# Layer 0's routing in four groups, weight splits moved into the cross attention, and weight loads issued in the first stage

## The chip, the cores and the metric

The kernel is one program on one core of one Trainium2 chip. The core has five engines that run their own instruction streams and meet only at semaphores: PE (TensorE, matrix multiply), DVE (VectorE), ACT (ScalarE), POOL (GpSimd) and SP (SyncE, which here only issues DMAs). The metric is the device time of one launch in microseconds, lower is better.

## The reference

The input x is 16 tiles of 128 tokens with 256 channels. Two decoder layers follow each other, and each adds three sublayers to x, each behind a layer norm:

```
x = x + L0_attn(norm(x))             # 32 heads, linear attention (relu, no softmax)
x = x + L0_xattn(norm(x), ctx, ctx)  # 16 heads, softmax over 128-token blocks, keys and values from ctx
x = x + L0_ffn(norm(x))              # 8 experts 256 -> 1024 -> 256 with gelu, best 2 of 8 per token
x = x + L1_attn(norm(x))             # causal softmax attention, 16 heads
x = x + L1_xattn(norm(x), ctx, ctx)  # softmax attention on ctx
x = x + L1_ffn(norm(x))              # 32 experts 256 -> 128 -> 256 with silu plus 8 "zero" experts, best 6 of 40
```

For layer 0's experts the reference computes, for every token, the softmax of eight router logits, takes the two largest, divides them by their sum, and adds to x the two experts' outputs with these weights.

## The kernel before

The activations stay in SBUF as `xs`, 16 tiles of 128 tokens. The work is a chain of stages; each stage is a block in which all five engines run, and no engine passes the end of a block before all have reached it. A "group" is four tiles, a "half" is two.

1. **Start.** SP issues four loads of x and thirteen loads of weights (`into`, L2559), POOL writes constants.
2. **Linear attention** (`linear_attention`). PE waits for all thirteen weight loads (semaphore `weights`), POOL too, before it computes the first group's norm. SP first clears `sent_rows`, the DRAM buffer for routed rows (5.9 MB, L1447), loads the bias `b1` of the experts (L1449), then loads "pieces" of the expert weights. The weights are 64 pieces of 128x512 fp32, eight per expert, in the experts' order. POOL turns a piece into a high and a low bf16 part (`pieces_split`: a copy L1475 and a subtraction L1478, with two small operations before them). There are two staging buffers, so SP's load of piece `at` waits until the semaphore `w_lo` says that piece `at - 2` has been split (`pieces_load`, L1457). Pieces 0 to 31 are split here, eight per group. In each group POOL splits two pieces, then computes the next group's norm, then splits six.
3. **Cross attention of layer 0** (`softmax_attention`, prefix `xa`). The context is read half by half into one buffer `cT` (256 KB). SP may load the next half as soon as PE has made the values of the last one (semaphore `v_full`, L429); behind each such load it clears 2 MB of another buffer (L422). PE, in the first tile of a half, makes the keys of the next half from `cT` (L657), between the transposes of the tile's first and last probabilities (L694), all in its program's order. POOL scales the probabilities of the next tile (L437), adds a bias (L350), and makes the norm (L343, L345).
4. **Routing of layer 0** (`route`). For all 16 tiles: norm, transposes, router logits; then, once for all 16 tiles, softmax, the two best, weights, and a plan (`plan_vector`) that gives each chosen (token, expert) pair a row in 23 blocks of 256 rows. Blocks are sorted by expert. Then POOL issues 32 scatter DMAs (L1546) that write the rows to `sent_rows`, and DVE adds the experts' output bias (L1618) that PE makes through a transposition of the weights (L1680, L1686).
5. **Experts of layer 0** (`gelu_blocks`). PE runs the 23 blocks; before a block of expert `e` it waits for that expert's pieces in `w_lo`. POOL loads and splits pieces 32 to 63 here (L1781, L1787, L1789).
6. Layer 1: causal attention, which gathers the experts' rows; cross attention; `dispatch`, which routes in rounds by functions whose names begin with `route_`; and the silu experts.

Of the kernel before, what the change touches and what calls it, by code (L numbers as in the profile page):

```python
# [57 lines left out]
def norm_buffers(sb, pre):  # L58
    return dict(st=sb(f"{pre}_st", [P, TG, 6]), mv=sb(f"{pre}_mv", [P, TG, 2]), ve=sb(f"{pre}_ve", [P, TG]),
                rs=sb(f"{pre}_rs", [P, TG]), xn=sb(f"{pre}_xn", [P, TG, C]), junk=sb(f"{pre}_junk", [P, 2]))  # L60
# [38 lines left out]

def linear_attention(nc, K, xs, W, M, share):  # L100

# [6 lines left out]
    with ExitStack() as ctx:  # L108
# [9 lines left out]
        k = sb("k", [P, TG, C])  # L118
        v1 = sb("v1", [P, TG, KC, P + 1])
# [92 lines left out]
        def _(act):  # L212
            act.wait_ge(S["ones"], 1)
# [31 lines left out]
        def _(pe):  # L245
            pe.wait_ge(K["s"]["weights"], 16 * K["n_weights"])
# [106 lines left out]
def softmax_attention(nc, K, xs, W, pre, ctx_dram=None, causal=False, G=None, loads=(), clear=None):  # L353
# [10 lines left out]
    with ExitStack() as ctx:  # L364
# [51 lines left out]
        if ctx_dram is not None:  # L416
            @block.sync
            def _(sp):
# [7 lines left out]
                zeros(bass.ds(0, rows))  # L426
                with sp.Fori(1, 2 * NG) as g:
                    sp.wait_ge(S["v_full"], g)
                    sp.dma_start(cT[:], ctx_dram[:, :, bass.ds(g * HK, HK)].rearrange("k p t -> p k t")).then_inc(S["ctx_in"], 16)  # L429
                    zeros(bass.ds(g * rows, rows))  # L430

        @block.gpsimd
        def _(pool):
# [34 lines left out]
            def body(i, last):  # L468
                for t, h, first, follows, more, ahead in steps(last):
# [7 lines left out]
                    if follows:  # L477
                        scale(i, t + 1)

# [295 lines left out]
def head_attention(nc, K, xs, W, ctx_dram, R, M, w_dram):  # L775
# [9 lines left out]
    with ExitStack() as ctx:  # L785
# [32 lines left out]
        L = route_scratch(lambda n, s, d=F32: sb("route_" + n, s, d))  # L818
# [127 lines left out]
        def _(pool):  # L946
# [40 lines left out]
            route_send(pool, M, 0, RB[0]["xn"], picks_of(0)[15:])  # L987
            pool.wait_ge(MS["placed"], 2)
            route_send(pool, M, 1, RB[1]["xn"], picks_of(1)[:SENT_IN_HEADS])
            pool.wait_ge(M["scattered"][0], 16 * len(picks_of(0)))  # L990
# [383 lines left out]
def plan_buffers(sb, pb, NE):  # L1374
    return dict(pre=sb("pre", [P, NT, NE]), cnt=sb("cnt", [P, NE]), more=sb("more", [P, NE, NT]), nb=sb("nb", [P, NE]),
                e0=sb("e0", [P, NE]), e1=sb("e1", [P, NE]), base=sb("base", [P, NE]), k1=sb("k1", [P, NT, NE]),
                k2=sb("k2", [P, NT, NE]), key=sb("key", [P, NT, NE]), p8=sb("p8", [P, NT, 8]), eq=sb("eq", [P, NT, NE]),
                eq2=sb("eq2", [P, NT, NE]),
                past=sb("past", [1, 64, NE]), owner=sb("owner", [1, 64]),
                before=pb("before", [P, NT * NE]), per_tile=pb("per_tile", [P, NT * NE]))  # L1380


def plan_vector(dve, S, L, K, M, NE):

    n = [0]

    def link(op):  # L1390
        n[0] += 1
        op.then_inc(S["plan"], 1)
        dve.wait_ge(S["plan"], n[0])

    def over_tiles(ap):
        return ap.unsqueeze(1).to_broadcast([P, NT, NE])

    per_tile = L["per_tile"][:].rearrange("p (t e) -> p t e", e=NE)
    dve.wait_ge(S["counted"], 1)
    link(dve.memset(L["pre"][:, 0, :], 0.0))  # L1400
    for t in range(1, NT):
        link(dve.tensor_tensor(L["pre"][:, t, :], L["pre"][:, t - 1, :], per_tile[:, t - 1, :], ALU.add))
    link(dve.tensor_tensor(L["cnt"][:], L["pre"][:, NT - 1, :], per_tile[:, NT - 1, :], ALU.add))

    link(dve.tensor_tensor(L["more"][:], L["cnt"][:].unsqueeze(2).to_broadcast([P, NE, NT]),
                           K["steps"][:, 0:NT].unsqueeze(1).to_broadcast([P, NE, NT]), ALU.is_gt))
    link(dve.tensor_reduce(L["nb"][:], L["more"][:], AX.X, ALU.add))
    src, dst = L["nb"], L["e0"]
    d = 1
    while d < NE:  # L1410
        dve.tensor_copy(dst[:, 0:d], src[:, 0:d])
        link(dve.tensor_tensor(dst[:, d:], src[:, d:], src[:, 0:NE - d], ALU.add))
        src, dst = dst, (L["e1"] if dst is L["e0"] else L["e0"])
        d *= 2
    end = src
    link(dve.tensor_tensor(L["base"][:], end[:], L["nb"][:], ALU.subtract))
    link(dve.tensor_scalar(dst[:], L["base"][:], float(BR), None, ALU.mult))
    base = dst
    link(dve.tensor_tensor(L["k1"][:], L["pre"][:], L["before"][:].rearrange("p (t e) -> p t e", e=NE), ALU.add))
    link(dve.tensor_tensor(L["k2"][:], L["k1"][:], over_tiles(base[:]), ALU.add))  # L1420

# [1260 lines left out]
```

## Time and profile before

| what | us |
|---|---|
| median of 3 runs (lowest, highest) | 1480.48 (1473.27, 1482.44) |
| the profiled execution's own time | 1481.63 |
| its span, first to last instruction | 1479.8 |
| linear attention, PE's first instruction to the boundary | 20.3 to 138 |
| cross attention of layer 0 | 138.6 to 315.4 |
| routing of layer 0 | 316.5 to 406.8 |
| experts of layer 0 | 406.8 to about 670 |

Over the whole span PE is busy 72%, DVE 58%, POOL 48%, ACT 45%. The 40 slices of the page show two weak places of PE in the first half of the span: slices 9 and 10 ("52" in a row that reads `3777688865289999993789865898775003999960`), which are the routing, and there the clock row reads 5, which is half of full speed. In the rows below, a row of a timeline has the start in us, the length in us, the engine, the source line, the operation, what it writes and reads, how many were merged, and in brackets how long the engine stood idle before it and what ended that. `SPq` and `POOLq` rows are DMAs being issued; their length is the issue, not the transfer.

### The profile page before, as it was taken

The numbers are of one execution on the slowest core, as the hardware profiler recorded it, in microseconds if no ns is written. First come the engines' busy times: TensorE is split into PE (matmuls) and PEld (weight loads), VectorE is DVE, ScalarE is ACT, GpSimd is POOL, SyncE is SP. The second block draws the span as 40 slices with busy tenths as digits, with TensorE's granted clock in tenths as the row PEclk, the third lists the DMA queues.
The fourth block names the chain that finished last, engine by engine and source line by source line (L and its number), as shares of the span: only waits on it lengthen the run. The fifth ranks groups of instructions, "written<-read, shape, count | busy, mean of one in ns | idle before, by whom it ended". The sixth has DMA issues, their size and how long they took to land. (4 is left out here: it accounts for less than half of the span.)

```text
span 1479.8 us, 28723 instructions
## 1 busy us (share of the span) xinstructions
PE 1067.4 (72%) x8703; PEld 818.3 (55%) x8704; DVE 852.7 (58%) x2011; ACT 664.1 (45%) x2339; POOL 706.1 (48%) x835
## 2 busy tenths in 40 slices
PE   3777688865289999993789865898775003999960
PEld 1554566653178889882566643565554002888750
DVE  1553567655146555551788754676865971557773
ACT  1221577741045455451576742866641331555540
POOL 2776455532678500003666543543366783006675
PEclk9899999975589999996999996998775555999995
DMA  8324233300244311103100006554513662668873
GB/s 288 87 71 135 73 121 128 128 1 21 92 136 133 109 43 46 54 22 113 30 23 20 15 15 100 101 108 79 113 69 100 229 212 89 192 188 255 257 225 94
DMA packets 129948, 159.43 MB, mean 108 GB/s; under 512 B 13840, under 2 KB 106318, under 8 KB 129856
## 3 DMA queue, kind: packets, MB, share of 16 engines
q1 hardware_dynamic: 113648, 118.63, 28.3%
q0 software_dynamic: 14848, 38.59, 8.5%
q10 hardware_dynamic: 1360, 1.05, 0.5%
q8 instruction: 50, 0.82, 0.2%
q14 instruction: 42, 0.34, 0.1%
HBM read 88.72 MB, written 72.88 MB: 109 GB/s over the span
## 5 line engine op out<-in xcount | busy, mean ns | idle before, releaser
L2328 POOL DMA_INDIRECT se_got<-back,m_place x96 | 99.8, 1040 | 124.4 <-DMA back<-se_yr 96.0
L1177 ACT ACTIVATE ha_p<-ha_sc,ha_nm 128x128 f32<-128x128 f32 x256 | 91.6, 402 | 68.3 <-PE ha_tp L1302 50.0
L446 POOL DMA_INDIRECT sa_got<-back_rows,place x32 | 32.9, 1028 | 179.3 <-POOLq L33 170.5
L1806 DVE TENSOR_TENSOR gb_hb<-gb_ph,sp_b 128x512 f32<-128x512 f32 x92 | 63.7, 692 | 93.3 <-PE gb_ph L1890 91.3
L950 POOL TENSOR_TENSOR ha_p<-ha_p,ha_rz 128x512 f32<-128x512 f32 x64 | 65.8, 1048 | 107.6 <-DVE ha_rz L1000 107.6
L609 ACT ACTIVATE sa_p<-sa_sc,sa_nm 128x128 f32<-128x128 f32 x256 | 90.8, 389 | 35.3 <-DVE sa_nm L490 32.1
L609 ACT ACTIVATE xa_p<-xa_sc,xa_nm 128x128 f32<-128x128 f32 x256 | 90.8, 389 | 27.3 <-PE xa_tp L694 15.8
L1890 PE MATMUL gb_ph<-gb_xh,sp_wh 128*128 128x256 bf16 x368 | 101.5, 276 | 0.7 <-issue 0.7
L1890 PE MATMUL gb_ph<-gb_xh,sp_wl 128*128 128x256 bf16 x368 | 101.5, 276 | 0.0
L1890 PE MATMUL gb_ph<-gb_xl,sp_wh 128*128 128x256 bf16 x368 | 101.5, 276 | 0.0
L437 POOL TENSOR_TENSOR xa_p<-xa_p,xa_rz 128x512 f32<-128x512 f32 x64 | 65.1, 1042 | 66.9 <-DVE xa_rz L494 66.9
L2424 PE MATMUL se_px<-ident,se_xr 128*128 128x128 f32 x256 | 39.6, 280 | 73.0 <-DMA se_xr<-sent 73.0
L1840 ACT ACTIVATE gb_hf<-gb_hb 128x512 f32<-128x512 f32 x92 | 57.8, 628 | 75.4 <-DVE gb_hb L1806 75.4
L437 POOL TENSOR_TENSOR sa_p<-sa_p,sa_rz 128x512 f32<-128x512 f32 x64 | 67.0, 1069 | 50.2 <-DVE sa_rz L494 50.0
L2394 ACT ACTIVATE se_yr<-se_py 128x512 f32<-128x512 f32 x64 | 38.2, 598 | 79.3 <-PE se_py L2453 79.3
L2434 PE MATMUL se_pg<-m_wh,se_xh 128*128 x256 | 71.3, 279 | 3.1 <-issue 1.1
L2424 PEld LDWEIGHTS se_px<-ident,se_xr 128*128 128x128 f32 x256 | 31.0, 145 | 73.4 <-DMA se_xr<-sent 73.3
L2434 PE MATMUL se_pg<-m_wl,se_xh 128*128 x256 | 70.8, 277 | 0.0
L2434 PE MATMUL se_pg<-m_wh,se_xl 128*128 x256 | 70.8, 277 | 0.0
L1904 PE MATMUL gb_py<-sp_wh,gb_hh 128*128 x368 | 70.3, 273 | 0.3 <-DVE gb_hl L1810 0.3
L1904 PE MATMUL gb_py<-sp_wl,gb_hh 128*128 x368 | 70.2, 273 | 0.0
L1904 PE MATMUL gb_py<-sp_wh,gb_hl 128*128 x368 | 70.2, 273 | 0.0
(441 smaller groups left out, 3380.8 us busy)
## 6 DMA issues: line engine op xcount, KB each, us to landing
sent<-sp_zero SPq DMA_DIRECT2D x8, 2048.0 KB, 7.9
se_xr<-sent SPq DMA_DIRECT2D x64, 256.0 KB, 3.3
back<-se_yr SPq DMA_DIRECT2D x64, 256.0 KB, 3.6
m_stage<-in_L_ffn_w SPq DMA_DIRECT2D x32, 384.0 KB, 4.7
sp_stage<-in_L_ffn_w SPq DMA_DIRECT2D x32, 256.0 KB, 2.6
sp_stage<-in_L_ffn_w POOLq DMA_DIRECT2D x32, 256.0 KB, 3.0
sent_rows<-sp_zero SPq DMA_DIRECT2D x1, 5888.0 KB, 19.3
gb_xr<-sent_rows SPq DMA_DIRECT2D x23, 256.0 KB, 2.9
```

What stands on the lines that cost most here:

```text
L437: pool.tensor_tensor(p[:, b], p[:, b], rz[:, b, :].unsqueeze(2).to_broadcast([P, 4, P]), ALU.mult).then_inc(S["scaled"], 1)
L609: op = act.activation(p[:, b, j, :], sc[b][:, j, :], ACT.Exp, bias=nm[:, b, j:j + 1], accum_out=z[:, b, j:j + 1])
L950: pool.tensor_tensor(p[:, b], p[:, b], rz[:, b, :].unsqueeze(2).to_broadcast([P, 4, P]), ALU.mult).then_inc(S["scaled"], 1)
L1177: op = act.activation(p[:, b, j, :], sc[b][:, j, :], ACT.Exp, bias=nm[:, b, j:j + 1], accum_out=z[:, b, j:j + 1])
L1806: dve.tensor_tensor(hb[:, u % 2], ph[u % 4][:], b1, ALU.add).then_inc(S["biased"], 1)
L1840: act.activation(hf[:, u % 2], hb[:, u % 2], ACT.Gelu_apprx_tanh)
L1890: op = pe.matmul(ph[u % 4][:, j, :], W[w][:, bass.ds(e * 2, 1), at:at + P].rearrange("p a n -> p (a n)"), x[:, m % 4, kc, :], start=(n == ...
L1904: op = pe.matmul(py[m % 2][:, a * C:(a + 1) * C], h[:, u % 4, j, a * P:(a + 1) * P], W[w][:, bass.ds(e * 2 + 1, 1), at:at + C].rearrange(" ...
L2328: pool.indirect_dma_start(out=got[:, t, c, :], out_offset=None, in_=M["back"][0:2 * done[k] * P, :], in_offset=bass.IndirectOffsetOnAxis(a ...
L2394: act.activation(yr[:, m % NY], py[m % 2][:], ACT.Copy).then_inc(S["y_out"], 1)
L2424: op = pe.transpose(px[m % 2][:, c, a, :], xr[:, m % NX, a, c * P:(c + 1) * P], K["ident"][:])
L2434: op = pe.matmul(pg[m % 2][:, a, :], x[:, m % 2, kc, a, :], part(w, es[2 * m + a], kc * C), start=(n == 0), stop=(n == 3 * KC - 1))
```

## The change

Three things change, and the diff below is cut to them; the text of the functions named `route_...` is moved from layer 1's part with `M["rounds"]`, `M["ROWS"]`, `M["NE"]`, `M["NR"]` in place of constants.

**Loads.** The start issues only three of the thirteen weight loads (those of the linear attention, semaphore `early`). The other ten and the clearing of `sent_rows` are issued by SP as the linear attention begins, ahead of the first pieces. `b1` is loaded in the routing. ACT runs one small Relu at the start of the stage.

**Pieces.** The cross attention loads and splits 16 more pieces (32 to 47), one per tile; the expert stage keeps 16.

**Routing.** `route` becomes `route_blocks`: each group gets its own norm buffer, logits, softmax, choice, weights, ranks and places, and its own eight scatters; the rows of `xn` are sent from where the norm left them, so ACT's copies are gone. Blocks are filled round by round: group 0's pairs open blocks for all experts they need, later groups fill them up and open more.

```diff
@@ linear_attention, SP and POOL
-            split_load(sp, M)
+            sp.wait_ge(M["s"]["zeroed"], 1)
+            sp.dma_start(M["sent"].rearrange("(b p) c -> p b c", p=P),
+                         M["zero"][:].unsqueeze(1).to_broadcast([P, M["NB"] * BR // P, C])).then_inc(M["s"]["cleared"], 16)
+            for dst, src in loads:
+                sp.dma_start(dst[:], src).then_inc(K["s"]["weights"], 16)
             with sp.Fori(0, NG) as i:
                 pieces_load(sp, M, i, *share)
...
+            pool.memset(M["zero"][:], 0.0).then_inc(M["s"]["zeroed"], 1)
             pool.memset(v1[:, :, :, P:P + 1], 1.0).then_inc(S["ones"], 1)
-            pool.wait_ge(K["s"]["x"], 16 * NG)
-            pool.wait_ge(K["s"]["weights"], 16 * K["n_weights"])
-            pool.memset(M["zero"][:], 0.0).then_inc(M["s"]["zeroed"], 1)
             pool.wait_ge(M["s"]["zeroed"], 1)
             pool.sem_inc(M["s"]["w_lo"], 2)
+            pool.wait_ge(K["s"]["x"], 16 * NG)
             norm_pool(pool, S, B, K, 0)
+            pool.wait_ge(K["s"]["early"], 16 * K["n_early"])
             bias_pool(pool, S, xs, W["bp"], 0)
@@ softmax_attention, SP and POOL
                     sp.wait_ge(S["v_full"], g)
                     sp.dma_start(cT[:], ctx_dram[:, :, bass.ds(g * HK, HK)].rearrange("k p t -> p k t")).then_inc(S["ctx_in"], 16)
                     zeros(bass.ds(g * rows, rows))
+                    pieces_load(sp, split, g, NG * IN_LINEAR, HT)
...
                     if follows:
                         scale(i, t + 1)
+                    if split is not None:
+                        pieces_split(pool, split, i, (NG * IN_LINEAR, TG), (t,))
@@ route_blocks (new), DVE
+            for g in range(NG):
+                dve.wait_ge(S["logits"], g + 1)
+                route_shift(dve, M, L, lg).then_inc(S["shifted"], 1)
+                if g + 1 < NG:
+                    norm_apply(dve, S, Bs[g + 1], xs, g + 1)
+                route_softmax(dve, M, L, R, g)
+                route_choose(dve, M, L)
+                route_normed_weights(dve, M, L, g)
+                dve.wait_ge(S["counted"], g + 1)
+                link(dve, M, route_ranks(dve, M, L, g, rank, tot[:]))
+                route_round(dve, M, L, g)
+            route_owners(dve, M, before, *owner_scratch)
+            dve.sem_inc(S["weighed"], 1)
+            for g in range(NG):
+                route_shares(dve, M, g, eq, eq2, sums, 1.0)
+                biased(g)
@@ route_blocks (new), POOL
+            for g in range(NG):
+                norm_pool(pool, S, Bs[g], K, g)
+            for g in range(NG):
+                pool.wait_ge(S["placed"], g + 1)
+                route_send(pool, M, g, xn[g], picks_of(M, g))
@@ decoder
-            softmax_attention(nc, K, xs, WX, "xa", ctx_dram=A["ctx_T"], clear=(sent1, M0["zero"]))
+            softmax_attention(nc, K, xs, WX, "xa", ctx_dram=A["ctx_T"], clear=(sent1, M0["zero"]), split=M0)
...
-            gelu_blocks(nc, K, M0, NE0, H0, NG * IN_LINEAR)
+            gelu_blocks(nc, K, M0, NE0, H0, NG * IN_LINEAR + NT)
```

`NG * IN_LINEAR` is 32, `HT` is 2, `TG` is 4, `NT` is 16. In the routing, PE begins the bias part (transposes of the weights, then the product with the experts' biases) only after `weighed`, which now comes after the last round; before, it followed the choice.

SP in the loop of the cross attention, before. `xa_cT` is the context buffer, `sp_stage` the piece buffer; the wait in the row `ISA` is the one on `v_full`, which got the number of an older semaphore.

```order
L427 UNCONDITIONAL_BRANCH
L429 ISA [waits la_den_inv]
L429 DMA xa_cT<-in_ctx_T 128x2x256
L422 ISA
L422 DMA sent<-sp_zero 128x16x256
L427 REGISTER_ALU
L427 COMPARE_AND_BRANCH
```

The same loop with the change:

```order
L435 UNCONDITIONAL_BRANCH
L437 ISA [waits la_den_inv]
L437 DMA xa_cT<-in_ctx_T 128x2x256
L429 ISA
L429 DMA sent1<-sp_zero 128x16x256
L1389 ISA
L1390 ISA [waits sp_w_lo]
L1390 DMA sp_stage<-in_L0_ffn_w 128x512
L1389 REGISTER_ALU
L1390 ISA [waits sp_w_lo]
L1390 DMA sp_stage<-in_L0_ffn_w 128x512
L435 REGISTER_ALU
```

Two loads of pieces, each behind a wait on `w_lo`, now stand between one load of the context and the next.

POOL in the same loop with the change, the first tile of a half and the start of its second tile (before, the rows with `sp_` are not there):

```order
L446 TENSOR_TENSOR xa_p<-xa_p,xa_rz 128x512 [waits xa_zinv] x2
L1406 ISA
L1399 TENSOR_TENSOR sp_junk<-sp_zero 128x1 [waits sp_w_in0]
L1408 ISA
L1408 COPY sp_wh<-sp_stage 128x512
L1409 REGISTER_ALU
L1399 TENSOR_TENSOR sp_junk<-sp_zero 128x1 [waits sp_w_hi]
L1411 REGISTER_ALU
L1411 TENSOR_TENSOR sp_wl<-sp_stage,sp_wh 128x512
L348 REGISTER_ALU
L349 TENSOR_TENSOR xa_n_ve<-xa_n_mv,eps 128x2 [waits la_moments]
```

The split of tile t stands behind the scaling of tile t+1's probabilities.

## Rows read from the trace of the kernel before

**Rows 1.** Timeline, SP, steady part of the cross attention.

```profile
202.03 0.38 SPq L429 DMA_DIRECT2D xa_cT<-in_ctx_T  x1
202.64 0.39 SPq L422 DMA_DIRECT2D sent<-sp_zero  x1
221.37 0.38 SPq L429 DMA_DIRECT2D xa_cT<-in_ctx_T  x1
```

**Rows 2.** Timeline, POOL and PE, the same stretch of the cross attention.

```profile
203.48 2.04 POOL L437 TENSOR_TENSOR xa_p<-xa_p,xa_rz 128x512 f32<-128x512 f32 x2 [1.52 <-DVE xa_rz L494]
222.83 2.04 POOL L437 TENSOR_TENSOR xa_p<-xa_p,xa_rz 128x512 f32<-128x512 f32 x2 [1.52 <-DVE xa_rz L494]
...
205.18 1.13 PE L657 MATMUL xa_mx<-xa_cT,w_L_xattn_Wk 128*128 128x256 f32 x4
224.52 1.13 PE L657 MATMUL xa_mx<-xa_cT,w_L_xattn_Wk 128*128 128x256 f32 x4
```

**Rows 3.** Tile view of `xa_cT`: from issue to landing of its loads.

```profile
DMA to landing us min/median/max: 3.0/3.1/3.6
```

**Rows 4.** Timeline, one piece split in the linear attention (POOL), and SP's next load.

```profile
103.83 0.19 POOL L1466 TENSOR_TENSOR sp_junk<-sp_zero 128x1 f32<-128x1 f32 x1
...
104.79 1.16 POOL L1478 TENSOR_TENSOR sp_wl<-sp_stage,sp_wh 128x512 f32 x1
...
106.11 2.41 SPq L1457 DMA_DIRECT2D sp_stage<-in_L_ffn_w  x2
```

**Rows 5.** Windows: stretch, length, busy per engine (instructions), clock, DMA share, GB/s.

```profile
156.00:162.00 6.00, 0.00 (x0) 0.00 (x0) 3.30 (x10) 5.56 (x32) 2.70 (x4) 0.79 0.24 81
162.00:164.00 2.00, 1.82 (x16) 1.22 (x16) 1.58 (x4) 0.13 (x2) 1.77 (x3) 0.50 0.00 0
166.20:167.00 0.80, 0.80 (x6) 0.75 (x5) 0.80 (x2) 0.80 (x5) 0.00 (x0) 0.94 0.00 0
```

**Rows 6.** Timeline, start and first group of the linear attention.

```profile
20.35 1.09 PE L256 MATMUL la_mx<-ident,la_n_xn 128*128 128x128 f32 x4 [20.35 <-DVE la_n_xn L75]
38.74 0.19 POOL L1466 TENSOR_TENSOR sp_junk<-sp_zero 128x1 f32<-128x1 f32 x1 [15.48 <-DMA sp_stage<-in_L_ffn_w]
44.25 2.21 DVE L75 TENSOR_SCALAR la_n_xn<-xs,la_n_mv,la_n_rs 128x256 f32 x4 [1.65 <-POOL la_n_rs L88]
```

**Rows 7.** Windows, the DMA queue while `sent_rows` is cleared.

```profile
19.50:36.00 16.50, 13.69 (x29) 6.47 (x30) 2.20 (x4) 5.25 (x12) 3.22 (x5) 1.00 1.04 347
```

**Rows 8.** Timeline, routing: first logits, first and last scatter, next stage's first loads.

```profile
326.62 0.19 DVE L1578 TENSOR_REDUCE r_nm<-r_lg 128x4 f32<-128x32 f32 x1 [0.62 <-PE r_lg L1668]
...
360.79 1.29 POOL L1546 DMA_INDIRECT sent_rows<-xn_rows,place  x1 [24.35 <-DVE place L1427]
...
400.72 0.97 POOL L1546 DMA_INDIRECT sent_rows<-xn_rows,place  x1 [0.30 <-issue]
406.78 1.91 SPq L1752 DMA_DIRECT2D gb_xr<-sent_rows  x4
```

**Rows 9.** Timeline, routing: transposes of group 1's weights, last addition of the bias.

```profile
365.10 1.02 PE L1680 MATMUL r_pt<-ident,rw 128*8 128x128 f32 x4
...
381.48 0.42 DVE L1618 TENSOR_TENSOR xs<-xs,r_pbias 128x256 f32<-128x256 f32 x1 [0.43 <-PE r_pbias L1686]
```

**Rows 10.** Timeline, DVE, layer 1's `dispatch`: first operation of a group, of a round, the places.

```profile
1151.87 0.32 DVE L1982 TENSOR_REDUCE rt_nm<-rt_lg 128x4 f32<-128x160 f32 x1
...
1156.55 0.19 DVE L2025 TENSOR_TENSOR rt_u<-m_cnt,m_cap 128x32 f32<-128x32 f32 x1 [0.25 <-PE rt_tot L2104]
...
1160.33 0.17 DVE L2060 SCALAR_TENSOR_TENSOR m_place<-m_p,rt_miss 128x16 int32<-128x16 f32 x1
...
1160.64 0.19 DVE L2063 TENSOR_TENSOR m_after<-m_after,rt_grown 128x32 f32<-128x32 f32 x1
```

**Rows 11.** Windows, instructions on `sp_wl`; tile view of `gb_py`, first and last start.

```profile
410.00:504.00 94.00, 60.88 (x257) 25.57 (x257) 39.23 (x32) 0.95 0.44 133
...
L1904 PE MATMUL gb_py<-sp_wh,gb_hh x368: 272/273/281, 420.4 to 667.5; 128*128 x184
```

More of the change, by code:

```diff
@@ new lines, in route_ends @@
+def route_ends(dve, M, L, k):
+    N = M["ROWS"]
+    old, now = k % 2, 1 - k % 2
+    cnt, end = M["cnt"][:, now], M["ends"][:, k + 1]
+    link(dve, M, dve.tensor_scalar(L["round"][:], cnt, N / 2 - 0.5, N * 2.0 ** 23, ALU.add, ALU.add))
+    link(dve, M, dve.tensor_scalar(M["cap"][:, now], L["round"][:], N * 2.0 ** 23, None, ALU.subtract))
+    link(dve, M, dve.tensor_tensor(L["new"][:], M["cap"][:, now], M["cap"][:, old], ALU.subtract))
+    link(dve, M, dve.tensor_tensor_scan(end, M["ones"][:], L["new"][:], M["ends"][:, k, M["NR"] - 1:M["NR"]], ALU.mult, ALU.add))
+    link(dve, M, dve.scalar_tensor_tensor(out=L["base"][:], in0=end, scalar=1.0, in1=L["new"][:], op0=ALU.add, op1=ALU.subtract))
+    link(dve, M, dve.scalar_tensor_tensor(out=L["d"][:], in0=M["after"][:], scalar=1.0, in1=L["base"][:], op0=ALU.add, op1=ALU.subtract))
@@ new lines, in route_round, with route_owners @@
+def route_round(dve, M, L, k):
+    route_ends(dve, M, L, k)
+    route_keys(dve, M, L, k)
+    route_places(dve, M, L, k)
+def route_owners(dve, M, before, count, whole, rounds):
+    link(dve, M, dve.tensor_scalar(before[:], M["ends"][:, 1:], M["blocks"][:], None, ALU.is_le))
+    link(dve, M, dve.tensor_reduce(count[:], before[:], AX.XY, ALU.add))
+    link(dve, M, dve.tensor_scalar(whole[:], count[:], 0.5 - M["NR"] / 2, M["NR"] * 1.5 * 2.0 ** 23, ALU.add, ALU.add))
+    link(dve, M, dve.tensor_scalar(rounds[:], whole[:], M["NR"] * 1.5 * 2.0 ** 23, None, ALU.subtract))
+    dve.tensor_tensor(M["own"][:], count[:], rounds[:], ALU.subtract).then_inc(M["s"]["own_ready"], 1)
@@ new lines, in route_logits, with route_counts @@
+def route_logits(pe, L, R, lg, tiles):
+    for t in tiles:
+        for kc in range(KC):
+            op = pe.matmul(lg[:, t, :], L["rxT"][:, kc, t * P:(t + 1) * P], R["w"][:, kc, :], start=(kc == 0), stop=(kc == KC - 1))
+    return op
+def route_counts(pe, K, M, k, rank, tot):
+    _, first, end = M["rounds"][k]
+    for t in range(first, end):
+        for b in range(first, t):
+            pe.matmul(rank[:, t, :], K["all1"][:], M["sel"][:, b, :], start=(b == first), stop=False)
+        pe.matmul(rank[:, t, :], K["earlier"][:], M["sel"][:, t, :], start=(t == first), stop=True)
+    for t in range(first, end):
+        op = pe.matmul(tot, K["all1"][:], M["sel"][:, t, :], start=(t == first), stop=(t == end - 1))
+    return op
@@ new lines, in route_blocks @@
+        xn = [sb(f"rows{g}", [P, TG, C]) for g in range(NG)]
+        Bs = [norm_buffers(sb, f"n{g}", xn[g]) for g in range(NG)]
+        M.update(s0=M["s"], links=[0], rounds=[(g, 0, TG) for g in range(NG)], NR=NE, ROWS=BR, own=sb("own", [P, 1]), blocks=sb("blocks", [P, 1]),
+                 ones=sb("ones", [P, NE]), cnt=sb("cnt", [P, 2, NE]), cap=sb("cap", [P, 2, NE]), after=sb("after", [P, NE]),
+                 ends=sb("ends", [P, NG + 1, NE]), key=sb("key", [P, NT, NE]), p8=sb("p8", [P, NT, 8]),
+                 sel=sb("sel", [P, TG, NE], BF16), wt=M["rw"])
@@ new lines, in route_blocks @@
+        L = route_scratch(sb, M)
+        block_i = sb("block_i", [P, 1], mybir.dt.int32)
+        eq, eq2 = (sb(n, [P, TG, TOP, NE]) for n in ("eq", "eq2"))
+        sums = sb("sums", [P, TG, TOP])
+        before = sb("before", [P, NG, NE])
+        owner_scratch = [sb(n, [P, 1]) for n in ("count", "whole", "rounds")]
+        cwT = sb("cwT", [NE, TG, P])
+        mx = [pb(f"mx{b}", [P, 512]) for b in range(2)]
+        small = pb("small", [P, 512])
+        lg = small[:, 0:TG * NE].rearrange("p (t e) -> p t e", t=TG)
```

601 lines of the change are left out of this document (216 added, 385 removed).

## The prediction

> **What bounds the kernel now.** I read the timeline of each stage engine by engine, then the windows for the clock, then the order of SP and POOL for what moves. Three places matter.
>
> *Cross attention.* A half (two tiles) takes 221.37 - 202.03 = 19.34 us, by the loads of the context [rows 1]. The load is issued at 202.03, lands 3.1 us later [rows 3], at 205.1, and PE makes the next keys from it at 205.18 [rows 2]. So this load has no slack at all. POOL has slack: it ends the scaling of the next tile at 203.48 + 2.04 = 205.52 and stood idle 1.52 us in the middle of it.
>
> *Routing.* It is one serial chain: the first logits are there at 326.62, the first scatter starts at 360.79, the 32nd ends at 401.69, and the next stage loads its first rows at 406.78 [rows 8]. The 32 scatters take 40.9 us, 1.28 us each, and they cannot be shortened, only begun earlier.
>
> *Start.* PE begins at 20.35, but the second group is held by something else: DVE applies its norm at 44.25 after 1.65 us idle for POOL, and POOL had first to split two pieces, the first of which had landed at 38.74 [rows 6], behind the clearing of `sent_rows` in the same queue.
>
> **The change, part by part.** Sums are against the profiled execution, 1481.6 us, which is 1.1 us above the median shown.
>
> *Start: -3 us.* With x and three weights only, 3.3 MB stand ahead of the clearing. The queue moves 347 GB/s [rows 7], I let the transfers begin at 3 us: x and early weights to 12.4, clearing (6.0 MB) to 29.8, ten loads (1.3 MB) to 33.6, first piece (0.26 MB) to 34.4, in POOL's hands at 35 instead of 38.7. PE can start about 6 us earlier, with ScalarE's table already loaded, but it gains nothing: POOL has the two pieces ahead of group 1's norm in its program, so that norm moves with the pieces, by 3.7 us. I take 3, since the ten loads have some with small descriptors. Bounds: 0 (the ten loads take as long as they save) and -7 (pieces arrive early enough for PE's own lead).
>
> *Cross attention, the context load: +40 us.* The order rows of SP show the two piece loads inside the loop, each behind a wait on `w_lo`, ahead of the next context load. The second wait is for the piece that POOL splits in the second tile of a half, and POOL does that after it has scaled the next tile. From the rows: the scaling ends at 205.52; a split takes from 103.83 to 104.79 + 1.16 = 105.95, that is 2.12 us, and SP issues 0.16 us later [rows 4]; so the piece load goes out at 207.8. The context load follows one issue later, 0.61 us (202.03 to 202.64 [rows 1]), at 208.4, lands 3.1 us on at 211.5, and a little later still because 256 KB of piece are in the queue ahead of it (0.75 us at 347 GB/s, of which 0.6 has passed): 211.8. The keys come at 211.8 instead of 205.18, 6.6 us late. PE's program is in order, so the transposes behind the keys wait too; with them wait ACT (last copy, later exponentials), DVE (key scaling, the last maximum) and then POOL. I found no slack that gives it back: from the keys at 205.18 to the end of the next half's scaling at 222.83 + 2.04 = 224.87 is 19.7 us, as long as the half itself, and the next split starts from there. So each half that is hit becomes 6.6 us longer. The load of half 1 is not hit (its piece waits are met from before), halves 2 to 7 are: six times 6.6 is 40. Bounds 6.2 and 7.2 each (queue: 0.15 to 0.75 of delay), 37 to 43. The splits of even tiles delay only a norm that is applied behind POOL's next scaling, and the last tiles have no scaling left that a split could delay: 0.
>
> The Trainium skill, "DMA: Bandwidth & Descriptors", section "Anatomy of one DMA", gives a transfer as 2.0 us plus its bytes over 436 GB/s, for DMAs of the software path; that would be 2.6 us for this load, and the sum above would be 3 us smaller. This load was measured at 3.1 [rows 3], and that is used. The Trainium skill, "GPSIMD Engine Reference", section "Key points", says that GpSimd shares its SBUF interfaces with VectorE and they contend, which speaks against splits beside a busy DVE; if it doubled the split, that would be 13 us more by an estimate from the page and 2.12 us.
>
> *Cross attention, the clock: +12 us.* While PE stood idle in 156 to 162 the granted clock fell (mean 0.79), the next two us ran at 0.50, that is 1.2 GHz, and at 166.2 to 167 it was back at 0.94 [rows 5], 4.1 us after work began. The new waits leave PE idle for about the same 6 us. Behind the keys PE has 3 us of unbroken work on the chain; at half clock for 4.1 us this ends 2.05 us later. Six times: 12. Bounds 0 (the clock does not fall) and 15.
>
> *Routing: -18 us.* The first logits come no earlier, 326.6; DVE has three more groups' statistics ahead of them, for which I add 0.3: 326.9. A group on DVE: layer 1's same functions take 1156.55 - 1151.87 = 4.7 us from the logits to the first rank, with 160 columns for our 32, of which I take 3.9 (which has softmax, choice, PE's counts), plus 1.1 for the division by the sum (five small operations), partly beside the counts, plus 1.4 for the next group's norm; a round takes 1160.83 - 1156.55 = 4.3 [rows 10]. With the waits 9.4 us, the last group 8.0. The places of group 0 are known at 335.9, one group's scatters take 10.2 us, so POOL never starves: 336.8 + 40.9 = 377.7, and 5.1 us to the next stage as before [rows 8]: 382.8. But the bias part now starts later. The last round ends at 326.9 + 3 x 9.4 + 8.0 = 363.1, block owners 1.1, one transpose 0.4: the weights' first transposes at 364.6. Before, three groups of it took from 365.10 to 381.90, 16.8 us [rows 9], 5.4 us a group; four from 364.6 end at 386.8. With the last copy and 1.2 us to the next stage that is 388.3, later than the scatters. So DVE and PE's bias part become the end of this stage: 406.8 - 388.3 = 18.5; I take 18. Bounds: -24 if only the scatters bound, -10 if each group waits 2 us for PE.
>
> *Experts: 0.* Blocks now come in the order experts 0 to 7, so expert 7's pieces are wanted at block 7. The second products run from 420.4 to 667.5 [rows 11], 23 blocks at nearly 11 us each, so block 7 begins about 75 us in. POOL split 32 pieces in 94 us [rows 11], 16 take 47. With all 32 left here it would have been late; with 16 it is over 25 us early. `b1` is loaded beside the routing on an idle SP: 0.
>
> **Sum.** 1481.6 - 3 + 40 + 12 - 18 = 1512.6, less 1.1 for the median: 1512.
>
> **The rivals.**
>
> *B, the waits come but the clock holds (0.25).* For it: in the steady part PE is dense before the idle time. Against it: the one idle time of this length in the stage did lower it [rows 5]. Time: 1500.
>
> *C, part of the lateness is absorbed (0.10).* If some slack gives back half of each wait and the clock holds, the stage costs 20 and not 52: 1481. Against it: keys to scaling is the whole period [rows 2].
>
> *D, the context load is not late (0.08), the other side.* Mechanism: a context load whose landing stays at or before 205.2 in rows' terms, because POOL finishes the split in its idle time, ahead of the scaling's second half. It decides at one point: the split must end by 201.0 (205.2 less 3.1, 0.3, 0.6 and 0.16). Then only start and routing count: 1481.6 - 3 - 18 - 1.1 = 1459. Against it: the order of POOL has the split behind the scaling, and the order of SP the context load behind the split.
>
> The forecast (A) has 0.57.
>
> **Numbers.** About 1% (15 us) is what a measurement can tell. A and B are slower by over 1% (above 1495): 0.82. C is within: 0.10. D is faster: 0.08. Range: from B with the smallest waits and the larger routing gain (1481.6 - 5 + 37 - 22 - 1, 1490) to A with the largest waits (43 + 15, start 0, routing -14), 1523. It leaves out C, D and a little above.
>
> **What the profile after will show.** Context loads spaced 26 to 28 us from the third on, each about 0.6 us after a piece load; "PE xa_mx <- DMA xa_cT" among the longest waits with about 6 waits of 6 us; windows of clock 0.5 behind them. The routing 70 to 73 us long, DVE's bias additions ending after the last scatter. No wait of PE on `w_lo` in the experts. The second norm of the linear attention at about 41. Wrong would be: the context load before the split, a half of 19 us, or a routing in which scatters wait for places.

## The result and the profile after

The change made the kernel slower: 1507.0 us (1504.1 to 1508.5) against 1481.5 us (1473.3 to 1484.5) for the kernel before. The ratio is 1.0178, with a 95% interval of 1.0141 to 1.0216. The forecast was 1512, with a range of 1490 to 1523. The profiled execution took 1507.87 us, of which 1505.0 are the span (before 1481.63 and 1479.8).

The first load that SP issues in a stage marks where the stage begins. This gives the account of the difference:

| stretch | before, us | after, us | difference | the sum had |
|---|---|---|---|---|
| start to the first context load (start, linear attention) | 138.60 | 134.87 | -3.7 | -3 |
| to the routing (cross attention) | 177.9 | 231.0 | +53.1 | +52 |
| to the first rows of the experts (routing) | 90.3 | 69.2 | -21.1 | -18 |
| to layer 1's first weights (experts) | 266.0 | 264.8 | -1.2 | 0 |
| to the end (layer 1) | 807.0 | 805.1 | -1.9 | 0 |

The last row is no effect of the change: over the fourteen profiles of this study the same stretch varied from 802 to 809 us. Against the forecast, the 5 to 6 us that are missing from 1512 are the routing (3 us), the start, the experts and this last row; the cross attention cost 1 us more than the sum had.

**Windows**, the cross attention before, then the three middle stages of the changed kernel. The columns are stretch, length, busy time of each engine (instructions), granted clock, DMA share and GB/s.

```profile
138.60:315.40 176.80, 140.28 (x1312) 102.40 (x1312) 109.53 (x249) 114.49 (x569) 85.13 (x98) 0.96 0.32 108
134.90:364.90 230.00, 153.51 (x1312) 113.19 (x1312) 110.02 (x249) 115.44 (x569) 116.92 (x162) 0.86 0.30 101
365.90:435.10 69.20, 43.20 (x201) 32.25 (x201) 49.29 (x278) 8.05 (x16) 36.77 (x41) 0.51 0.18 62
435.10:700.00 264.90, 255.84 (x2300) 227.35 (x2300) 141.08 (x207) 129.69 (x231) 38.17 (x48) 0.98 0.20 62
```

In the cross attention PE has the same 1312 matmuls before and after, in a stage that is 53 us longer; its mean clock there falls from 0.96 to 0.86. The time went into waiting and a lower clock, not into work.

**Cross attention, timeline of SP, POOL and PE** at the place that [rows 1] and [rows 2] show of before. In brackets stands the idle time before a row and what ended it.

```profile
208.30 2.04 POOL L446 TENSOR_TENSOR xa_p<-xa_p,xa_rz 128x512 f32<-128x512 f32 x2 [1.53 <-DVE xa_rz L505]
210.30 0.20 POOL L1399 TENSOR_TENSOR sp_junk<-sp_zero 128x1 f32<-128x1 f32 x1
...
211.26 1.16 POOL L1411 TENSOR_TENSOR sp_wl<-sp_stage,sp_wh 128x512 f32 x1
...
212.58 0.34 SPq L1390 DMA_DIRECT2D sp_stage<-in_L_ffn_w  x1
213.51 0.38 SPq L437 DMA_DIRECT2D xa_cT<-in_ctx_T  x1
...
216.81 2.07 PE L668 MATMUL xa_mx<-xa_cT,w_L_xattn_Wk 128*128 128x256 f32 x4 [6.69 <-DMA xa_cT<-in_ctx_T]
218.67 1.78 PE L705 MATMUL xa_tp<-ident,xa_p 128*128 128x128 f32 x8
220.28 1.03 PE L668 MATMUL xa_mx<-xa_cT,w_L_xattn_Wk 128*128 128x256 f32 x4
```

This is the forecast's chain. The scaling ends at 210.34 and the split at 212.42. SP's piece load goes out 0.16 us later, the context load 0.93 us behind it, and the context lands 3.3 us on. The keys come 6.5 us after the scaling; before, they came 0.3 us before its end. The context loads are now 28.0, 27.5, 27.5, 29.1 and 28.3 us apart, where they were 19.34 [rows 1]; the interval ahead of the first of these grew from 33.2 to 40.0 us.

**Waits** in 134 to 364 us (us in total, times, longest), and the **windows** around that idle time and behind it:

```profile
POOL xa_p L446 <- DVE xa_rz L505: 92.2, 24, 11.3
ACT xa_pT L626 <- PE xa_tp L705: 54.1, 7, 8.5
DVE xa_pT L527 <- PE xa_tp L705: 50.8, 16, 8.1
PE xa_mx L668 <- DMA xa_cT<-in_ctx_T: 47.7, 7, 7.3
```

```profile
209.00:216.80 7.80, 1.12 (x11) 0.88 (x9) 2.90 (x5) 3.40 (x17) 4.70 (x8) 0.78 0.33 101
216.80:221.00 4.20, 4.19 (x16) 3.59 (x16) 0.69 (x1) 0.52 (x2) 0.00 (x0) 0.60 1.08 383
```

The last of the four waits is the cause, though it is the smallest; the experiments below show it. The other three are waits of POOL, ACT and DVE for PE's transposes or for each other, downstream of it by the order of the programs. The second window shows the price on top: right behind the idle time the granted clock is 0.60, mostly the lower level of 1.2 GHz. In the rows above, the first four keys take 2.07 us and the second four 1.03.

**Routing**, timeline: the first logits' first operation, the places of group 0, the second group, the first and the last scatter, the weights' first transposes, the last addition of the bias, and the next stage.

```profile
375.90 0.16 DVE L1447 TENSOR_REDUCE r_nm<-r_small 128x4 f32<-128x32 f32 x1
...
384.05 0.19 DVE L1539 SCALAR_TENSOR_TENSOR place<-r_p,r_miss 128x32 int32<-128x32 f32 x1
...
384.56 0.19 DVE L1447 TENSOR_REDUCE r_nm<-r_small 128x4 f32<-128x32 f32 x1
...
385.21 1.26 POOL L1593 DMA_INDIRECT sent_rows<-r_rows,place  x1 [7.60 <-DVE place L1539]
...
411.62 1.06 PE L1742 MATMUL r_pt<-ident,rw 128*8 128x128 f32 x4
...
425.20 0.97 POOL L1593 DMA_INDIRECT sent_rows<-r_rows,place  x1 [0.30 <-issue]
...
433.75 0.42 DVE L1659 TENSOR_TENSOR xs<-xs,r_pbias 128x256 f32<-128x256 f32 x1 [0.43 <-PE r_pbias L1748]
...
435.09 1.93 SPq L1815 DMA_DIRECT2D gb_xr<-sent_rows  x4
```

The first scatter is issued 9.3 us after the first logits' operation; before it was 34 us [rows 8]. The scatters then run without a gap. The bias part ends 8 us after the last scatter was issued, so it ends the stage, as forecast.

### The profile page after: what moved, and what is told of

Its sections match the earlier page's. It is cut to its first block and busy times, and to the rows that moved or that the text cites. A ratio compares the mean times of both kernels' runs of the same rounds, so it can differ in the third digit from the quotient of the medians.

```text
span 1505.0 us, 28891 instructions
## 1 busy us (share of the span) xinstructions
PE 1079.3 (72%) x8745; PEld 831.5 (55%) x8759; DVE 865.7 (58%) x2089; ACT 661.4 (44%) x2319; POOL 698.5 (46%) x850
```

## The experiments

The theory: the stage grew because each context load stands in SP's queue behind a piece load whose wait for `w_lo` is met only after a split (6.9 us a half), and because PE's clock falls in the idle time (1.5 to 2 us a half). The main rival: the splits as such are too much for POOL in this stage.

**The context load ahead.** The same splits at the same places on POOL; on SP each piece load goes out later and behind the context.

```
 with sp.Fori(1, 2 * NG) as g:
     sp.wait_ge(S["v_full"], g)
     sp.dma_start(cT[:], ...)                 # context of half g
+    piece(g * 2 + (N0 - 1), 1)               # N0 = 32: odd piece of half g - 1
+    piece(g * 2 + N0, 0)                     # even piece of half g
     zeros(bass.ds(g * rows, rows))
-    pieces_load(sp, split, g, NG * IN_LINEAR, HT)
...                                           # the first and the last pieces, outside the loop
```

> The changed kernel (profiled execution 1507.9 us) with one other order on SP in the cross attention: the context load goes out directly behind its own wait for the values, then the two piece loads, each one half later than in the change so that its wait for w_lo is already met, and the clearing last. POOL splits the same 16 pieces at the same places. If the 53.4 us that the cross attention grew by are the context load waiting behind w_lo, with the clock that falls in the wait, the halves go back from 27.5 to 19.3 to 20 us, the waits of PE for xa_cT go from 47.7 us to under 8, and the time to 1507.9 - 50 = 1456 to 1460. Rival: the splits themselves sit on POOL's path (16 x 2.12 us = 34 us), so a half stays at 23.6 us and the time falls only by 53 - 34 = 19, to 1489.

Measured: 1465.1 us, ratio to before 0.9886 (0.9867 to 0.9905). The rival falls (1489 was its number), but the time is 5 us above the range that was expected (1456 to 1460): a half is 20.86 us, not 19.34, and PE still waits 17.2 us for the context, 7 times. The tile view of `xa_cT` and SP's timeline in this run say why:

```profile
DMA to landing us min/median/max: 2.7/4.9/5.6
```

```profile
241.10 0.39 SPq L442 DMA_DIRECT2D xa_cT<-in_ctx_T  x1
246.87 10.93 SPq L434 DMA_DIRECT2D sp_stage<-in_L_ffn_w  x2
258.01 0.41 SPq L429 DMA_DIRECT2D sent<-sp_zero  x1
261.96 0.39 SPq L442 DMA_DIRECT2D xa_cT<-in_ctx_T  x1
```

My edit had shifted the pieces by too little: the first load still waited for the split (246.87), the second for the next one. That pushed the 2 MB clearing to 258.01, 4 us ahead of the next context load. At 347 GB/s [rows 7] the clearing takes 6 us by an estimate, so it was still moving then, and the context now landed in 4.9 us (median) in place of 3.1 [rows 3].

**The pieces one half later, the clearing between them.**

```
     sp.dma_start(cT[:], ...)
+    piece(g * 2 + (N0 - 2), 0)               # even piece of half g - 1: its wait is met
     zeros(bass.ds(g * rows, rows))
+    piece(g * 2 + (N0 - 1), 1)               # odd piece of half g - 1
-    pieces_load(sp, split, g, NG * IN_LINEAR, HT)
...
+piece(N0 + 4 * NG - 2, 0)                    # behind the loop
+piece(N0 + 4 * NG - 1, 1)
```

> The changed kernel, third order on SP in the cross attention: context load, the even piece of the half before (its w_lo wait is met), clearing, and then the odd piece, whose wait is met 2 to 3 us later. In the run with the context first (1465.1, halves of 20.86 us) the clearing went out 4 us ahead of the next context load, which landed in 4.9 us in place of 3.1. Theory: the 1.5 us a half that stayed are this landing behind 2 MB of clearing; now the clearing is early again and a half should take 19.3 to 19.5 us, so 1465.1 - 7 x 1.5 = 1455 (1453 to 1458). Rival: the splits on POOL hold those 1.5 us: unchanged, 1465.

Measured: 1451.3 us, ratio 0.9807 (0.9778 to 0.9835), 2 us below the expected range. By the profiles, 9.5 of the 14 us that it gained on the run before lie between the first context load and the experts, near the 10.5 that were expected (7 x 1.5); 4.4 lie in layer 1, where the two kernels are the same. Timeline of SP:

```profile
218.10 0.37 SPq L441 DMA_DIRECT2D xa_cT<-in_ctx_T  x1
218.78 0.35 SPq L434 DMA_DIRECT2D sp_stage<-in_L_ffn_w  x1
219.42 0.40 SPq L429 DMA_DIRECT2D sent<-sp_zero  x1
223.84 0.35 SPq L434 DMA_DIRECT2D sp_stage<-in_L_ffn_w  x1
237.44 0.37 SPq L441 DMA_DIRECT2D xa_cT<-in_ctx_T  x1
```

A half is 19.34 us again, to the hundredth, with all 16 splits on POOL. The context lands in 2.8 us (median), and PE waits for it once in the stage, at its start. So the splits cost nothing here; the order on SP was the whole price.

**The change without the splits.** `split=None` in the cross attention, no piece loads there, and the experts begin with piece 32 as before.

> The changed kernel without splits in the cross attention: all 32 remaining pieces are split by POOL in the experts, as before the change; routing by groups and the loads of the start stay. The cross attention should be 176.8 us long again (-53.4). In the experts expert e's weights are wanted at block e, 11 us a block: expert 7 from 440 + 77 = 517, while POOL at 2.9 us a piece is done 94 us after 441, at 535: PE waits some 5 to 18 us for w_lo that it did not wait for before. Theory: 1507.9 - 53.4 + 10 = 1465 (1459 to 1473). Rival: pieces are never late (the blocks are slower than POOL): 1454.

Measured: 1471.7 us, ratio 0.9941 (0.9917 to 0.9964), 6 us above my number. The halves are 19.34 us. The experts' stage is 283.2 us, 18.4 more than in the changed kernel, at the upper end of the 5 to 18 us that I had given it; PE's timeline shows the place:

```profile
479.45 0.39 PE L1952 MATMUL gb_ph<-gb_xh,sp_wh 128*128 128x256 bf16 x1 [9.82 <-POOL sp_wl L1850]
```

The row loads of the blocks in this stretch are 17.4 and 23.0 us apart instead of 11, which is the 18.4 us. So with blocks in the order of the experts, the routing by groups does need pieces split ahead of the experts: leaving the splits out is worth less than putting them in order.

**The splits alone.** The kernel before, with only SP's piece loads and POOL's splits in the cross attention (in the change's order) and `gelu_blocks` starting at piece 48.

> The kernel before with one part of the change only: SP's piece loads and POOL's 16 splits in the cross attention, in the change's order, and POOL starting in the experts with the 16 that are left. If this part alone makes the cross attention 53 us longer, and nothing in the old routing or the old experts was waiting for POOL's pieces: 1481.5 + 53 = 1534 (1529 to 1538). Rival: with expert order as before, fewer pieces in the experts give something back (the experts' stage took 266.0 us, with the groups 264.8): 1530 or less.

Measured: 1535.1 us, ratio 1.0364 (1.0337 to 1.0392). The cross attention and the old routing together take 323.6 us where they took 268.2; the experts' stage is 265.3 us (266.0 before), so it gives nothing back. PE waits for the context as in the changed kernel:

```profile
PE xa_mx L661 <- DMA xa_cT<-in_ctx_T: 47.8, 7, 7.3
```

This part of the change alone costs 55 us, and the others gave 28 of them back.

**Filling PE's idle time.** Ahead of each wait for the context, PE turns the identity into the free bank `xa_mx`; the keys overwrite it.

```
+for _ in range(28):     # and then 56
+    pe.transpose(mx[:, 0:P], K["ident"][:], K["ident"][:])
 pe.wait_ge(S["ctx_in"], i * 32 + h * 16 + 16)
```

> The changed kernel with 28 transposes of the identity into the free bank xa_mx ahead of each wait for the context (28 x 0.213 us = 6.0 us at full clock, less than the 6.7 us that PE idles there). They are extra work; the result is overwritten by the keys. If the fall of the clock costs 1.5 to 2 us in each of six halves, the half goes from 27.5 to 25.5 to 26 us and the time to 1496 to 1499. Rival 1: the clock is not what slows the 4 us behind the wait: 1508. Rival 2: the clock is already low when the transposes begin, they take 11.9 us and delay the keys: about 1535.

Measured: 1509.6 us, ratio 1.0182 (1.0163 to 1.0201). This decided nothing: the 28 transposes took 3.26 us and not 6, 4.0 us of idle time stayed, and the clock fell as before:

```profile
239.69 3.26 PE L677 MATMUL xa_mx<-ident 128*128 128x128 f32 x28
246.95 2.07 PE L668 MATMUL xa_mx<-xa_cT,w_L_xattn_Wk 128*128 128x256 f32 x4 [4.00 <-DMA xa_cT<-in_ctx_T]
```

```profile
246.50:250.60 4.10, 3.65 (x13) 3.18 (x14) 0.69 (x1) 0.00 (x0) 0.00 (x0) 0.58 1.07 376
```

So with 56:

> The changed kernel with 56 transposes of the identity ahead of each wait for the context. 28 took 3.26 us in the run before and left 4.0 us idle, and the granted clock was 0.58 in the 4.1 us behind it; 56 should take 6.5 us and leave under 1 us idle. If the idle time is what lowers the clock, the keys and the transposes behind them run at full speed (1.1 and 1.04 us and not 2.07 and 1.8) and six or seven halves become 1.5 us shorter: 1507.9 - 10 = 1498 (1496 to 1501). Rival: the clock falls in spite of the filling, or the first four keys are slow for another reason: 1508. If the filling delays the keys: up to 1515.

Measured: 1500.4 us, ratio 1.0127 (1.0098 to 1.0156). Timeline and window at the same place:

```profile
240.15 6.32 PE L677 MATMUL xa_mx<-ident 128*128 128x128 f32 x56
247.36 1.13 PE L668 MATMUL xa_mx<-xa_cT,w_L_xattn_Wk 128*128 128x256 f32 x4 [0.89 <-DMA xa_cT<-in_ctx_T]
```

```profile
247.30:251.40 4.10, 3.88 (x48) 3.08 (x48) 1.82 (x3) 2.00 (x9) 0.00 (x0) 1.00 1.08 382
```

The keys start no earlier in relation to their load, but the clock is 1.00 and they take 1.13 us. The five steady halves are 26.2 us (131.3 in all) where the changed kernel has 28.1 (140.3). This splits the term: 26.2 - 19.3 = 6.9 us a half are the wait, 1.8 the clock. Ahead of half 2, where PE had other limits, the filling itself cost 5.6 us. By the profiles the kernel is 4.5 us shorter up to the experts; another 2.4 us are layer 1, which the filling does not touch. So the 1498 that was expected came near (1500.4) in part by luck; the clock and the length of the halves carry the argument.

**The start: the ten loads put back ahead.** The ten loads are issued before the first stage, ahead of the three early ones.

> The changed kernel with the ten weight loads issued before the first stage again, ahead of the three that the first stage needs. The first two pieces then land about as late as they did before the change relative to the same queue (same bytes ahead of them), but PE's start moves by the ten loads. If the gain at the start is the whole 3.7 us that the first context load moved (138.60 to 134.87), it goes: 1511, context load at 138 to 139. Rival: the order of the ten loads and the clearing makes no difference to the pieces, which stand behind both in either order: 134 to 135, 1507, and the 3.7 us come from elsewhere (the second wait of POOL for x and all weights that the change removed).

Measured: 1508.3 us, ratio 1.0182 (1.0167 to 1.0198), the first context load at 132.62. The rival holds: the changed kernel issues the clearing at 5.64 and starts the second norm at 40.41; here it is

```profile
12.47 0.38 SPq L147 DMA_DIRECT2D sent_rows<-sp_zero  x1
```

```profile
39.93 2.21 DVE L75 TENSOR_SCALAR la_n_xn<-xs,la_n_mv,la_n_rs 128x256 f32 x4 [1.32 <-POOL la_n_rs L88]
```

Moving the ten loads gained nothing, and neither did PE's earlier start, which here goes back from 13.21 to 18.08 us. What then did? The window of 15 to 20 us, of before, of the changed kernel and of this run:

```profile
15.00:20.00 5.00, 0.00 (x0) 0.00 (x0) 0.21 (x1) 0.00 (x0) 1.56 (x3) 1.00 0.46 165
```

```profile
15.00:20.00 5.00, 4.53 (x9) 1.94 (x9) 0.00 (x0) 1.34 (x3) 1.12 (x2) 1.00 1.09 387
```

```profile
15.00:20.00 5.00, 1.72 (x7) 1.28 (x8) 1.38 (x4) 0.75 (x2) 2.37 (x4) 1.00 1.07 386
```

Before, the DMA engines were half empty (share 0.46), because SP waited until 18.28 us with the clearing. POOL released it only after all loads had landed. The next run puts back this wait.

**The clearing waits again.** On top of the run above, POOL's `memset` of the zeros stands behind its waits for x and the weights. The same edit puts POOL's first norm behind the wait for the weights, so PE begins at 20.78 and not at 18.08.

> The kernel with the ten loads ahead (1508.3, second norm at 39.93, clearing issued at 12.47), with one thing more put back: POOL writes the zeros and so releases the clearing only after x and the weights are in. The clearing should again go out at about 18.3, the DMA engines be half idle in 15 to 20 us (share 0.46 before the change, 1.07 with the loads ahead), the first piece be in POOL's hands at about 38.7 and the second norm start at 44.2. If the gain at the start is this wait of the clearing and nothing else: 4 us later, 1512 (1510 to 1514). Rival: the ordering of the loads and the early table load count too: under 2 us.

Measured: 1510.4 us, ratio 1.0209 (1.0185 to 1.0233).

```profile
18.62 0.38 SPq L147 DMA_DIRECT2D sent_rows<-sp_zero  x1
```

```profile
15.00:20.00 5.00, 0.00 (x0) 0.00 (x0) 0.00 (x0) 0.00 (x0) 1.37 (x3) 1.00 0.40 143
```

```profile
44.45 2.21 DVE L75 TENSOR_SCALAR la_n_xn<-xs,la_n_mv,la_n_rs 128x256 f32 x4 [2.20 <-POOL la_n_rs L88]
```

The second norm goes from 39.93 to 44.45 and the first context load to 138.20, within 0.4 us of the kernel before. POOL stands idle 15.2 us for the first piece, so it is the piece that comes late, and not the first norm. In the total only 2.2 us of it show, less than the intervals of the two ratios can tell; layer 1 took 803 us in this profile and 808 in the profile of the run above. The wait is the cause of the gain at the start, by the trace; by the medians alone it would not be shown.

**Two pieces ahead of the clearing.** In the changed kernel, the first two piece loads of the linear attention go out before the clearing.

```
+pieces_load(sp, M, 0, *share, some=range(2))
 sp.dma_start(M["sent"]..., M["zero"]...)      # the clearing
 for dst, src in loads: ...
+pieces_load(sp, M, 0, *share, some=range(2, share[1]))
+with sp.Fori(1, NG) as i:
-with sp.Fori(0, NG) as i:
     pieces_load(sp, M, i, *share)
```

> The changed kernel with the first two piece loads ahead of the clearing of sent_rows in SP's queue; everything else in the same order. If the second norm of the linear attention waits for POOL's two splits, and these for the landing behind the clearing, the norm of group 1 moves from 40.4 to about 32.5 us (DVE has its statistics at 30.9) and all behind it moves by 7 to 8 us: 1500. Rival: the third piece, still behind the clearing, or the next group's pieces take its place: gain 0 to 3, 1505 to 1508.

Measured: 1497.4 us, ratio 1.0097 (1.0075 to 1.0118), 9.6 us less than the changed kernel; the second norm starts at 33.83 instead of 40.41, and the first context load goes out at 127.66 instead of 134.87. POOL now waits for DVE's statistics and no longer for a piece:

```profile
32.38 0.20 POOL L86 TENSOR_TENSOR la_n_ve<-la_n_mv,eps 128x4 f32<-128x4 f32 x1 [11.73 <-DVE la_n_mv L69]
```

**Both orders together**, in one kernel.

> The order of the run above, and also the first two pieces ahead of the clearing in the first stage, which alone gave 1507.0 to 1497.4. If the two gains lie in different stages and simply add: 1455 - 8 to 10 = 1446 (1443 to 1450), below both kernels by over 2% . Rival: one takes back a part of the other: 1450 to 1456.

Measured: 1446.7 us, ratio 0.9776 (0.9748 to 0.9803). The number that was expected came out, but not as it was added up: it started from 1455, and the run before had given 1451.3, so by the medians the two pieces gave 4.6 us here and not the 9.6 that they gave alone. The two intervals are too wide to tell these apart. By the profiles the gains add: the first context load goes out at 127.54 instead of 135.42, 7.9 us earlier, and from there to the experts it is 246.3 us in this run and 246.6 in the other.

**The routing's end.** First, what binds it:

> The changed kernel with the bias part of layer 0's routing cut to 8 of 256 columns (the product of the weights with b2 and its addition; the rest of b2 is left out of the result). In the changed kernel the last addition ends at 434.2 and the next stage loads at 435.09, while the last scatter is issued by 426.2. If PE's and DVE's bias part ends the stage, it is now done by about 425 and the scatters become the end: last scatter 426.2, landing 2 to 3 us, next stage at 429.5 to 430.5, so 1507 - 5 = 1502 (1501 to 1504). Rival: something else ends it (the landing of the scatters, 8 us late): unchanged, 1507.

Measured: 1505.4 us, ratio 1.0170 (1.0145 to 1.0195). The last addition ends at 426.5 and the last scatter is issued at the same time, but the next stage starts only 5.2 us later:

```profile
425.50 0.97 POOL L1593 DMA_INDIRECT sent_rows<-r_rows,place  x1 [0.30 <-issue]
...
426.32 0.16 DVE L1659 TENSOR_TENSOR xs<-xs,r_pbias 128x8 f32<-128x8 f32 x1 [0.26 <-PE r_pbias L1748]
...
431.67 1.93 SPq L1815 DMA_DIRECT2D gb_xr<-sent_rows  x4
```

The bias part did end the stage: it is 65.4 us long here and 69.2 in the changed kernel, 3.8 us less. The rest of what was expected is missing because I had given the last scatter 2 to 3 us to the next stage, and it takes 5.2 us, as it took 5.1 before [rows 8]. In the median only 1.7 us show; the cross attention, which is the same, took 2 us more in this profile. With that number the scatters' own end in the changed kernel is 426.2 + 5.2 = 431.4, against 435.1.

Then a version that keeps the whole bias: on the kernel with both orders, four buffers for the turned weights. PE turns group g-1's weights behind the counts of group g, ScalarE copies them there, and only products and additions are left behind the last round.

```
-cwT = sb("cwT", [NE, TG, P])
+cwT = [sb(f"cwT{g}", [NE, TG, P]) for g in range(NG)]
...
 route_counts(pe, K, M, g, rank, tot[:]).then_inc(S["counted"], 1)
+if g:
+    weights(g - 1)      # four transposes of rw into pt
```

> The fastest so far (1446.7) and in the routing four buffers for the turned weights: PE turns group g-1's weights behind the counts of group g, ScalarE copies them there, and only the 16 products and additions stay behind the last round, at 0.97 us each instead of 5.5 us a group. They end 15.5 us after the last round (22 before), beside the last scatter's landing: 5 to 6 us less, 1441. Rival: the transposes and copies inside the groups (1.0 + 0.7 us) delay the next group's logits, 3 times up to 1.7 us, and the scatters starve: gain 0 to 2, 1445 to 1447.

Measured: 1440.5 us (1439.9 to 1444.1), ratio to before 0.9731 (0.9717 to 0.9746). From the last context load to the experts it is 102.2 us instead of 105.9, so the routing gives 3.7 us, what the scatters' own end allows. The last scatter's issue now ends at 363.75 and the next stage follows 5.2 us later:

```profile
368.95 1.92 SPq L1832 DMA_DIRECT2D gb_xr<-sent_rows  x4
```

The median fell by 6.2 us, and 5 to 6 had been expected; what is more than 3.7 lies in other stages, and the cause there was not looked for. This is the fastest version: 2.7% below the kernel before, 4.4% below the changed one.

## Why the prediction was right, and where it was not

*The context load, +40.* Right in place and mechanism. It was priced at 6.6 us in each of six halves. Filling the idle time leaves 6.9 a half, inside the bounds of 6.2 and 7.2. The missing 0.3 us are the step from piece load to context load, 0.93 us where the sum had 0.61. The landing was right: the sum let 3.4 us pass from the issue to the keys (208.4 to 211.8), and it was 3.3 in the row shown, 3.4 in the median of the stage. The order on SP, with POOL's work unchanged, takes all of it away.

*The clock, +12.* The mechanism is shown, 2.05 us a half in the sum and 1.8 measured. Together the two terms were 8.65 us a half and came out as 8.7. That the totals meet so closely (52 and 53) is in part luck: the interval ahead of half 2 grew by 6.8 us and the stretch behind the last context load by 3.0, which the sum did not have in this form.

*The routing, -18.* The stage became 21.1 us shorter. The step that was mis-sized is the group on DVE: 9.4 us in the sum, 8.66, 8.96 and 8.96 measured, 1.6 us less over the three. With the last group and the owners of the blocks it is 35.7 us from the first logits to the weights' first transposes, where the sum had 37.7. The first logits came 10.0 us into the stage and not 10.4, and the end 0.9 us after the last addition and not 1.5. The places of group 0 came 8.15 us after the first logits, not 9.0. The bias part took 22.5 us from the first transposes, the sum had 22.2, and it did end the stage.

*The start, -3.* The size was right (3.7); the cause was wrong, so this term is right by luck. I counted the bytes ahead of the clearing and so credited the ten loads; the sum let the transfers run without a gap, and never named the wait that had made the gap. With the ten loads ahead again the gain stays; with the clearing waiting again it goes. What the change had removed was POOL's wait ahead of the zeros, which had left the DMA engines half idle in 15 to 20 us. That PE's early start alone gains nothing held: with it 4.9 us later, the second norm came at 39.93 and not at 40.41.

*Experts, 0.* -1.2 us, and PE never waited for `w_lo`. The remark that all 32 pieces would have been late held as well: 18 us in the run without the splits.

*The rivals.* B (the clock holds) falls by the windows. C (lateness absorbed) falls: nothing is given back. D's condition, a context that lands in time, is what the third order on SP creates, by another way than POOL being early: D's number was 1459, and the run gave 1451.

*The signs.* Three were a little off: the context loads were 27.5 to 29.1 us apart (26 to 28 forecast), 0.93 us behind a piece load (0.6), and the routing took 69.2 us (70 to 73). The second norm at 40.41, the addition that ends behind the last scatter, the waits for the context and the low clock behind them came as forecast.

*The pages.* By the estimate from "DMA: Bandwidth & Descriptors", section "Anatomy of one DMA", the Trainium skill would have made the sum 3 us smaller. The loads landed in 3.0 to 3.8 us in the changed kernel, 3.1 (median) in the kernel before and 4.9 with a clearing 4 us ahead, so 2.6 is too short in each of them. The nearest are the runs with the third order on SP, with medians of 2.7 and 2.8; why they are below 3.1 stays open. The Trainium skill, "GPSIMD Engine Reference", section "Key points", names contention with VectorE instructions that are in a 2-port performance mode or have two inputs in SBUF. A split in the cross attention took 2.12 us (210.30 to 212.42), what it took in the linear attention [rows 4]. But DVE ran two reductions and a copy beside it, each with a single input that lies in PSUM, so this row does not test the rule.

## What to carry to other kernels

Before a load is added to a queue, look at what stands behind its wait: an issue with a wait holds back every later one, and the one that matters may belong to another chain. Issue in the order of need, let filler work lag until its wait is already met, and keep large transfers well away in time from the small one that an engine waits for. A gain whose size is right can still have another cause; putting back one piece at a time told the moved loads from the removed wait.

## What the runs showed of the hardware beyond what was expected

An issue on SP's queue can itself take long when much is queued. Behind the 5.9 MB clearing the next issue stood for 16.9 us in the changed kernel, though it waits for nothing in the program (timeline of SP):

```profile
5.64 0.38 SPq L147 DMA_DIRECT2D sent_rows<-sp_zero  x1
6.08 16.91 SPq L150 DMA_DIRECT2D w_L_xattn_Wq<-in_L_xattn_Wq  x1
```

In the kernel before, the load of `b1` stood 13.3 us in the same place; moved beside the routing, it takes 0.39 us. Everything behind it in SP's program stands too: the first piece is issued only at 30.07 us. That cost next to nothing here. In the run with the ten loads ahead, the first piece is issued right behind the clearing, at 13.21, and POOL has it at 34.35 instead of 34.89 us. But a program that counts such an issue at 0.4 us would be wrong.

A 2 MB clearing issued 4 us ahead of a 256 KB load stretched its landing from 3.1 to 4.9 us (up to 5.6); 18 us ahead of it, the landing was 2.8 us, and 3.1 in the kernel before, where the clearing is also 18.7 us ahead.

A transpose of the 128x128 identity took 0.116 us in the filling runs (28 in 3.26 us), little over half of what I had taken; eight transposes of probabilities take 1.04 us in the changed kernel's own timeline (209.08), 0.13 each, and I should have read it there. With 4.0 us of idle time left behind them the clock was 0.58, with 0.9 us it was 1.00.
